# Masked attention scores in SBUF: four products, then four sums, and the next scores wait for the products

**Profile.** The page is one execution under the profiler, slowest core; times in us unless marked ns, Lnnn a source line. Parts: engine busy times, 40 slices in busy tenths (PEclk is TensorE's granted clock), DMA queues, the critical chain, the costliest instruction groups (busy, mean ns, idle before and its releaser), DMA issues.

```text
span 275.6 us, 4804 instructions; the slowest of 8 cores (273.5 to 275.6 us)
## 1 busy us (share of the span) xinstructions
PE 238.2 (86%) x1768; PEld 189.1 (69%) x1768; DVE 184.2 (67%) x393; ACT 159.3 (58%) x349; POOL 111.1 (40%) x152
## 2 busy tenths in 40 slices
PE   0099998679898879995889799989998999999995
PEld 0076986456566558893666557768887989979795
DVE  1779656987878814858796878725999749552422
ACT  2282762886959852634786869855563644472320
POOL 1099699961001093197403910290063523080000
PEclk9999999999999999999899999999999999999999
DMA  5964875405000014013320040004036474000002
GB/s 74 356 221 153 251 272 205 152 21 212 0 0 2 26 54 152 2 19 134 78 114 0 4 152 2 0 4 152 0 102 224 166 273 153 0 2 0 2 0 76
DMA packets 5206, 26.28 MB, mean 95 GB/s; under 512 B 704, under 2 KB 960, under 8 KB 2496
## 3 DMA queue, kind: packets, MB, share of 16 engines
q1 hardware_dynamic: 5184, 25.98, 28.3%
HBM read 25.46 MB, written 0.52 MB: 94 GB/s over the span
## 4 chain that ended last, share of the span: by engine, by line
PE 67%; DVE 19%; issue 6%; ACT 4%; DMA 3%; SPq 0%; DVEq 0%; ACTq 0%
PE ps L832 15%; PE ps L818 12%; PE ps L999 7%; PE ps L1010 7%; PE ps L884 6%; PE ps L910 5%; PE ps L873 5%; DVE ps L632 5%; DVE tile L643 4%; DMA xr<-in_x 3%; DVE w L689 2%; PE ps L1050 2%; PE ps L1062 2%; PE ps L1031 2%; DVE xT L584 2%
## 5 line engine op out<-in xcount | busy, mean ns | idle before, releaser
L290 POOL TENSOR_TENSOR w<-staged,w 128x256 fp32r<-128x256 f32 x100 | 79.2, 826 | 63.8 <-ACT w L395 51.6
L632 DVE SCALAR_TENSOR_TENSOR ps<-ps,mask 128x512 f32<-128x512 f32 x64 | 42.8, 692 | 15.1 <-PE ps L873 15.1
L441 ACT ACTIVATE tile<-tile,least 128x512 f32<-128x512 f32 x64 | 45.9, 720 | 11.3 <-DVE least L643 11.3
L454 ACT ACTIVATE pT<-ps 128x512 f32<-128x512 f32 x64 | 37.5, 595 | 17.9 <-PE ps L884 17.7
L643 DVE CUSTOM_DVE_ANT_0 tile<-ps,away 128x512 f32<-128x512 f32 x64 | 42.4, 682 | 0.0
L884 PE MATMUL ps<-ident,tile 128*128 128x128 f32 x256 | 38.4, 282 | 3.2 <-ACT pT L454 3.2
L884 PEld LDWEIGHTS ps<-ident,tile 128*128 128x128 f32 x256 | 29.6, 143 | 16.0 <-ACT tile L441 6.6
L395 ACT ACTIVATE w<-staged 128x512 fp32r<-128x512 f32 x52 | 28.4, 620 | 7.2 <-PE ps L832 3.2
L818 PE MATMUL ps<-enc,w 128*128 128x512 f32 x96 | 30.1, 421 | 2.8 <-DVE keys L592 1.5
L313 POOL CAST queries<-scaled 128x256 fp32r<-128x256 f32 x6 | 2.4, 397 | 67.4 <-DVE scaled L668 67.4
L689 DVE TENSOR_TENSOR w<-staged,w 128x512 fp32r<-128x512 f32 x30 | 24.3, 852 | 4.2 <-ACT w L395 4.1
(11 more groups left out here) (83 smaller groups left out, 334.2 us busy)
## 6 DMA issues: line engine op xcount, KB each, us to landing
staged<-in_weights SPq DMA_DIRECT2D x20, 1024.0 KB, 5.2
staged<-in_enc SPq DMA_DIRECT2D x1, 1024.0 KB, 6.4
bias_out<-in_rows SPq DMA_DIRECT2D x3, 256.0 KB, 6.3
xr<-in_x SPq DMA_DIRECT2D x2, 256.0 KB, 5.4
xh<-in_x SPq DMA_DIRECT2D x2, 256.0 KB, 7.5
bias_v<-in_rows SPq DMA_DIRECT2D x2, 256.0 KB, 10.9
mask<-in_mask_self SPq DMA_DIRECT2D x1, 512.0 KB, 7.3
mask<-in_mask_cross SPq DMA_DIRECT2D x1, 512.0 KB, 3.3
```

Source lines behind the costliest of these rows:

```text
L290: last = pool.tensor_tensor(block_part(n, LO)[:, c, first:first + PIECE], staged[:, n % STAGES, c, first:first + PIECE], block_part(n, HI) ...
L441: act.activation(tile[:, u % TILES], tile[:, u % TILES], ACT.Exp, scale=-1.0, bias=least[:, u % TILES:u % TILES + 1], accum_out=rowsum[:, ...
L454: act.activation(pT[:, head % P_HEADS, :, t * P:(t + 1) * P], turn_bank(u).rearrange("p (k q) -> p k q", k=KT), ACT.Copy).then_inc(taken, 1)
L632: dve.scalar_tensor_tensor(score_bank(u) if j < KEPT else tile[:, u % TILES], score_bank(u), -float(HD) ** -0.5, mask[:, t], ALU.mult, ALU ...
```

**Old kernel.**

| | before |
|---|---|
| time, median of 3 | 277.51 us |
| time of the profiled execution | 277.38 us |
| its span on the slowest core | 275.6 us |
| TensorE (matmul) busy | 238.2 us, 86% |
| VectorE busy | 184.2 us, 67% |
| ScalarE busy | 159.3 us, 58% |
| GpSimd busy | 111.1 us, 40% |
| DMA, mean | 95 GB/s |

**Reference program.**

```python
scores = jnp.einsum('bhqd,bhkd->bhqk', q, k) / jnp.sqrt(jnp.float32(HD))
scores = scores * mask - 10000.0 * (1.0 - mask)
probs = jax.nn.softmax(scores, axis=-1)
return jnp.einsum('bhqk,bhkd->bhqd', probs, v)
```

**Patch.**

`apply_mask` writes every product to the unit's SBUF tile, not over the scores in PSUM, and waits for that tile to be free. `add_away` reads the tile and writes it in place. The order on VectorE was product, product, sum, product, sum, product, sum, sum; it is four products and then four sums. The scores of the next four units wait for the four products (`masked`) in place of the four sums (`added`). `KEPT` goes.

```diff
             def apply_mask(which, i):
                 u, (g, t, j) = which * UNITS + i, unit(i)
-                if j >= KEPT and u >= TILES:
+                if u >= TILES:
                     dve.wait_ge(turned, u - TILES + 1)
                 dve.wait_ge(scores, u // GH + 1)
-                dve.scalar_tensor_tensor(score_bank(u) if j < KEPT else tile[:, u % TILES], score_bank(u),
-                                         -float(HD) ** -0.5, mask[:, t], ALU.mult, ALU.mult).then_inc(masked, 1)
+                dve.scalar_tensor_tensor(tile[:, u % TILES], score_bank(u), -float(HD) ** -0.5, mask[:, t], ALU.mult,
+                                         ALU.mult).then_inc(masked, 1)

             def add_away(which, i):
                 u, (g, t, j) = which * UNITS + i, unit(i)
                 dve.wait_ge(masked, u + 1)
                 if i < GROUP:
                     dve.wait_ge(away_done, QT * which + t + 1)
-                if j < KEPT and u >= TILES:
-                    dve.wait_ge(turned, u - TILES + 1)
-                dve.tensor_tensor_reduce(out=tile[:, u % TILES], in0=score_bank(u) if j < KEPT else tile[:, u % TILES],
-                                         in1=away[:, t], scale=1.0, scalar=3.0e38, op0=ALU.add, op1=ALU.min,
+                dve.tensor_tensor_reduce(out=tile[:, u % TILES], in0=tile[:, u % TILES], in1=away[:, t], scale=1.0,
+                                         scalar=3.0e38, op0=ALU.add, op1=ALU.min,
                                          accum_out=least[:, u % TILES:u % TILES + 1]).then_inc(added, 1)
...
                     if i < UNITS:
                         apply_mask(which, i)
-                    if i < UNITS and i % GH:
-                        add_away(which, i - 1)
                     if i < UNITS and i % GH == GH - 1:
-                        add_away(which, i)
+                        for n in range(i - GH + 1, i + 1):
+                            add_away(which, n)
...
                 if u:
-                    pe.wait_ge(added, u)
+                    pe.wait_ge(masked, u)
```

More of the change, by code:

```diff
@@ L79 @@
 LAG = GH
-KEPT = 4
 INV_AT, SCALE_AT, PV_AT, SCALE_TAKE_AT, CTX_AT, ROUND_AT, REST_AT = 2, 3, 5, 3, 7, 7, 10
```

**Outcome.** New time over old: 1.071, so slower.

The kernel after takes 298.71 us (median of 4 executions, 296.98 to 311.49) against 277.43 us before: the ratio is 1.071, 95% interval 1.059 to 1.083. The change makes the kernel about 7% slower. In the profiled execution (296.98 us) six of the eight cores span 294.2 to 295.2 us, and two of them only 284.2 and 286.6 us.

The account below looks back on a forecast made before the run. In each attention's first three groups VectorE's chain, not TensorE, was the bound; TensorE left little to gain in later groups. Gains 0.5 + 2.0 + 1.0 less 0.6 gave 2.9 us: 274.8 from 277.51 us, range 271.2 to 279.0.

Parts of the forecast that it names:

- A sum beside a busy GpSimd costs 0.43 us more, and there are 15 of them: Both attention stages: about 10 self and 5 cross sums slow down, adding 4.5 and 2.3 us of VectorE work.
- The first sum of each four comes 1.2 us later; at the end of each stage that costs 0.3 us: End of each attention stage: first sum waits behind four products, not two; about 0.3 us lost in each, 0.6 in all.
- The next scores run beside the sums; 2.5 us gained in the first groups and 1.0 us later: First three groups: ceiling 1.84 us (self), 3.18 us (cross), leaving 0.5 and 2.0 after slower sums; later groups 0.5 per stage.
- The sum: Whole kernel: terms 0.5 + 2.0 + 1.0 - 0.6 = 2.9 us gained, hence about 274.8 us from 277.51.
- The way to the other side: Both stages: 15 slowed sums at 0.43 us all on the path, half the ceiling gained, 6.5 - 2.5, giving 281.5 us.

**Why the prediction was wrong.**

The main cause of the loss: the sum `add_away` now reads both operands from SBUF, and while GpSimd runs an unbroken stream of instructions that read SBUF, one such sum is kept out until the stream ends. In the profiled execution it took 12.85 us in place of 0.68 us, on six of eight cores. A single pause of GpSimd in the middle of that stream, and nothing else, cut it to 2.76 us and took away the group of slow cores, which is worth 9.4 us (295.0 against 285.6 us). The second cause is the order: four products and then four sums, with everything in PSUM and the old wait, brought the mean core from 274.4 to 282.8 us, 8.4 us, of which 5.1 us came back when only the last group of each attention got the old order.

Taken in steps, the 20.6 us between the mean core before (274.4 us) and a core with a lockout (295.0 us) are: 9.4 us for the lockout; 3.3 us that went with GpSimd's subtractions when memsets replaced them (285.6 to 282.3); 4.9 us for the order in the last group of each attention (282.3 to 277.4); and 3.0 us that stayed.

- **A sum beside a busy GpSimd costs 0.43 us more, and there are 15 of them.** This step failed. The row that it was taken from, a subtraction of 1.11 us, is the form in which the two engines take turns. That form exists, and its size was nearly right: on the two cores without a lockout 21 sums took over 0.8 us, up to 1.22, and VectorE's busy time in sums was 49.7 us against 42.4, 7.3 us more where the prediction had 6.8 (4.5 and 2.3). The form in which VectorE gets no turn was in no row of the kernel before, and it cost one sum 12.2 us. What could be read there was the exposure: GpSimd worked without a gap from 32.1 to 59.4 us, and the first sum began at 45.8 us. The Trainium skill, "SBUF — State Buffer", section "Who interferes with whom", says that a VectorE instruction with two SBUF inputs contends with a GpSimd instruction that reads SBUF. The trace agrees: before, with one operand in PSUM, no sum was over 0.69 us, and with both in SBUF a sum took 1.08 us beside casts and 0.68 us beside memsets, which only write. The Trainium skill, "SBUF — State Buffer", section "Summary: rules for kernel authors", has the second to issue blocked until the first finishes. The trace goes further: the sum was passed over by at least 14 GpSimd instructions (2 + 4 + 8) that began after it.
- **The first sum of each four comes 1.2 us later; at the end of each stage that costs 0.3 us.** This step failed too; the mechanism was right and the size was not. From the last self scores to the projection the slowest core took 17.29 us against 12.46, and in the cross stage 14.97 against 12.85: 4.8 and 2.1 us where 0.6 in all was forecast. I counted two products and overlooked that in the last group a vector instruction of another projection, which waits for ScalarE, stands between the products: in the kernel with the order alone changed the first exponential came 6.0 us behind the last scores (95.59 and 89.55 us), before 3.2 us (92.64 and 89.49), so the delay was 2.9 us and not 1.2. In the self stage TensorE was idle 5.0 us of that stretch against 2.8; the other 2.6 us of the 4.8 are its work at a granted clock of 0.80 in the mean against 1.00, for which the prediction had no term.
- **The next scores run beside the sums; 2.5 us gained in the first groups and 1.0 us later.** Borne out in part. With GpSimd's subtractions replaced by memsets the first three groups took 16.9 us in the self stage against 18.1, so the overlap is real. But the four groups behind them took 28.9 us against 27.8, and from first to last scores the stage stayed at 45.8 us against 45.9. That second loss is there with the order alone too (28.7 us), without the early scores, so it goes with the order; what in the order costs it was not tested.
- **The sum.** The prediction's own count left minus 0.5 us of the self stage and put plus 0.5 into the sum, and 277.51 - 2.9 is 274.6 and not 274.8. Neither slip matters beside a miss of 24 us.
- **The way to the other side.** The prediction's worst case, all the slowed sums on the path, was 281.5 us: the right suspect, priced in the mild form. The measured 298.71 us lies 19.7 us above the end of the range.
- **What held.** The product into SBUF costs no more (676 ns against 692 with its result in PSUM), and behind the attentions nothing changed: from the projection after the self stage to the first cross scores 21.89 us against 21.91.

Open: why on some cores VectorE and GpSimd take turns and on others GpSimd keeps going. With the products and sums in SBUF and nothing else changed, as with the whole change, cores of one execution fell on either side. The instant doesn't tell them apart as far as the trace resolves it: in the kernel after, the next GpSimd instruction began 64 to 96 ns behind the start of the first sum on the six cores with a lockout, and 72 and 90 ns behind it on the two that took turns. Open too is the part of the order that stayed when only the last group of each attention got the old order back (277.7 against 274.4 us): about 1 us of it lies in the groups of the self stage and the rest around the ends. There TensorE was idle 3.3 us from the last self scores to the projection on every core, and the stretch took 13.0 us at a clock of 1.00, 14.2 to 14.3 us at 0.88 and 15.6 us at 0.80. No run shows why the clock differed between cores.

**What to carry to other kernels.**

Before a VectorE operand moves from PSUM to SBUF, count the SBUF operands of each instruction, and look for a long GpSimd stream beside it: two of them make it a candidate for a wait that lasts as long as the stream, not as long as one instruction. A row that shows contention at some cost gives the mild form only, so put what is left of GpSimd's unbroken stream behind the first such instruction into the range (here 45.8 to 59.4 us in the trace of the kernel before, and 12.85 us measured), and look at all cores: a kernel waits for its slowest. And an order that bunches one kind of work is judged at the end of a stage, where nothing is left to run beside it.

**What the runs showed of the hardware.**

- One VectorE instruction of 0.68 us, both inputs in SBUF, lasted 11.84 to 14.07 us beside a GpSimd stream without a gap, in two kernels (five cores with only the products and sums moved to SBUF, six with the whole change). It ended 0.55 us after the stream, and 0.55 us after GpSimd was made to pause.
- During such a lockout GpSimd lost nothing: eight subtractions in 5.51 us, 5.58 us in the kernel before. Where the two took turns, a sum took up to 1.22 us and a subtraction 1.2 us in place of 0.7; beside GpSimd's additions of 128x512 a sum took 1.75 us.
- Two cores of one execution met the same GpSimd stream at the same point, to within 10 ns, and one was locked out for 12.85 us while the other took turns.
- The stretch behind the last self scores came at a mean granted clock of 1.00, 0.88 or 0.80 by core, in the same kernel and execution and with the same 3.3 us of TensorE idle. The core with 0.80 took 2.9 us longer up to the first cross scores (37.8 against 34.9 us). In the kernel after, where TensorE was idle 4.1 to 5.0 us of that stretch, all eight cores had 0.71 to 0.89 in it.
